# Convolution of one channel half moved to VectorE, and a selection table built from 32 columns, in the projections of a state-space layer

**Profile.** One profiled execution on the slowest core, in us unless ns is written; L12 is line 12 of the kernel. 1 busy time (PEld: TensorE's weight loads), 2 busy tenths in 40 slices (PEclk: granted clock), 3 DMA queues, 4 the chain that ended last, 5 costly groups with the idle time before them and its releaser, 6 DMA issues. The chain is left out here.

```text
span 1390.2 us, 25183 instructions
## 1 busy us (share of the span) xinstructions
PE 1105.0 (79%) x8349; PEld 715.7 (51%) x8349; DVE 887.8 (64%) x2979; ACT 680.5 (49%) x1260; POOL 575.9 (41%) x745
## 2 busy tenths in 40 slices
PE   8977777778198553399937999859986999899998
PEld 3322222336198553399925777624334777654545
DVE  3499899986455455477559888643958777850200
ACT  2686666644044301132217888628655888642221
POOL 6489889863634315444426344020014555100000
PEclk9989999999589865599969999969996999999999
DMA  2999000001422207211020000020002000000000
GB/s 61 158 190 174 0 1 0 0 1 44 156 63 60 88 6 226 57 45 46 32 69 2 3 2 2 2 57 1 1 0 86 3 3 3 3 1 0 15 0 16
DMA packets 80456, 58.31 MB, mean 42 GB/s; under 512 B 14043, under 2 KB 69221, under 8 KB 80326
## 3 DMA queue, kind: packets, MB, share of 16 engines
q1 hardware_dynamic: 74630, 45.20, 15.6%
q0 software_dynamic: 4544, 9.38, 1.9%
q10 hardware_dynamic: 1152, 2.10, 0.4%
HBM read 28.13 MB, written 28.52 MB: 41 GB/s over the span
## 5 line engine op out<-in xcount | busy, mean ns | idle before, releaser
L724 PE MATMUL bank<-hC,ident 128*128 128x512 f32 x256 | 130.2, 632 | 44.9 <-POOL hC L1005 42.7
L1005 POOL TENSOR_TENSOR hC<-h,Cs 128x1024 f32<-128x1024 f32 x64 | 150.6, 2353 | 36.8 <-DVE h L904 36.3
L904 DVE TENSOR_TENSOR_SCAN h<-bank,state,dBx 128x512 f32<-128x512 f32 x128 | 157.3, 1270 | 2.2
L1386 POOL DMA_INDIRECT moe_answers<-moe_yw,moe_xg x78 | 83.6, 1072 | 129.1 <-DVE moe_yw L1563 71.0
L2554 DVE CUSTOM_DVE_ANT_0 decay_below<-bank,decay_q_mask 128x256 bf16<-128x256 f32 x256 | 97.3, 419 | 23.4 <-PE bank L2366 22.4
L2554 DVE CUSTOM_DVE_ANT_0 window_below<-bank,window_q_mask 128x192 bf16<-128x192 f32 x256 | 80.4, 353 | 30.1 <-PE bank L2366 28.5
L724 PEld LDWEIGHTS bank<-hC,ident 128*128 128x128 f32 x256 | 45.1, 193 | 105.7 <-POOL hC L1005 67.6
L821 ACT ACTIVATE bank<-dt,A 128x512 f32<-128x512 f32 x128 | 83.2, 683 | 19.1 <-DVE h L904 17.5
L2494 ACT ACTIVATE decay_pb<-bank 128x512 f32<-128x512 f32 x128 | 76.2, 598 | 33.3 <-PE bank L2381 32.7
L1457 PE MATMUL bank<-moe_xgT,moe_wac 128*128 128x128 f32 x624 | 87.3, 286 | 6.4 <-issue 4.1
L1472 PE MATMUL bank<-moe_wd,moe_hT 128*128 x624 | 83.0, 278 | 5.7 <-DVE moe_hT L1550 2.7
(11 more groups left out here) (481 smaller groups left out, 2840.8 us busy)
## 6 DMA issues: line engine op xcount, KB each, us to landing
moe_slots<-blank SPq DMA_DIRECT2D x16, 1040.0 KB, 17.7
moe_xg<-moe_slots SPq DMA_DIRECT2D x78, 65.0 KB, 1.9
moe_wa<-in_moe_w SPq DMA_DIRECT2D x2, 2048.0 KB, 9.6
moe_back<-moe_answers SPq DMA_DIRECT2D x8, 256.0 KB, 5.6
moe_back<-moe_answers ACTq DMA_DIRECT2D x8, 256.0 KB, 5.7
moe_wu<-in_moe_wu SPq DMA_DIRECT2D x1, 2048.0 KB
deep_w<-in_deep_w SPq DMA_DIRECT2D x3, 512.0 KB
moe_answers<-moe_yw,moe_xg POOLq DMA_INDIRECT x78, 2.5
```

What stands on the lines that cost most here:

```text
L724: last = nc.tensor.matmul(sum_bank(hh)[:], k.ident[:], hC[:, u % 2, hh, :], start=(n == 0), stop=(n == NS - 1))
L904: v.tensor_tensor_scan(h[:, u % 2, hh, :], decay_bank(u, hh)[:], dBx[:, u % 2, hh, :], state[:, n, hh:hh + 1], ALU.mult, ALU.add).then_inc ...
L1005: g.tensor_tensor(hC[:, u % 2], h[:, u % 2], Cs[:, u % 2, None, :].to_broadcast([P, H, CW]), ALU.mult).then_inc(q_hC, 1)
L1386: nc.gpsimd.indirect_dma_start(answers, bass.IndirectOffsetOnAxis(index, 0), yw[:, i % NY, :], None)\
```

**Old kernel.**

| what | before |
| --- | --- |
| median of 3 runs | 1393.71 us (1391.81 to 1393.86) |
| profiled execution, its own time | 1391.92 us |
| its span | 1390.2 us |
| TensorE busy | 1105.0 us (79%) |
| VectorE busy | 887.8 us (64%) |
| ScalarE busy | 680.5 us (49%) |
| GpSimd busy | 575.9 us (41%) |

**Reference program.**

```python
def _mamba(x, in_proj_w, conv_w, conv_b, x_proj_w, dt_proj_w, ...):
    xz = x @ in_proj_w
    xi, z = jnp.split(xz, 2, axis=-1)
    xc = lax.conv_general_dilated(xi.transpose(0, 2, 1), conv_w, padding=[(D_CONV - 1, 0)],
                                  feature_group_count=D_INNER, ...)      # D_CONV = 4
    xc = _silu(xc + conv_b[None, :, None]).transpose(0, 2, 1)
    x_dbl = xc @ x_proj_w
    dt, Bm, Cm = jnp.split(x_dbl, [DT_RANK, DT_RANK + D_STATE], axis=-1)
    dt = jax.nn.softplus(dt @ dt_proj_w + dt_proj_b)
    ...
    def step(h, inp):
        dA = jnp.exp(dt_t[..., None] * A)
        h = dA * h + dt_t[..., None] * B_t[:, None, :] * x_t[..., None]
        y = jnp.sum(h * C_t[:, None, :], axis=-1)
        return (h, y)
```

**Change tried.** The second half of the channels is projected by one matmul per chunk. ScalarE copies the result to `xi` (the buffer of `k.xnT`), VectorE convolves it in four operations, and ScalarE applies Silu to that. The first half stays as it was. GpSimd selects in `chosen` (128 x 32) instead of `sel` (128 x 4096), and ScalarE spreads it to `sel` in four operations, two in each of the first two rounds. A DMA loads the second half's taps by channel. GpSimd's own normalisation of two chunks waits for the last convolution.

```diff
-        cwr = sb("cwr", [1, KC * DI])
+        cwr = sb("cwr", [1, KC * P])
+        cw1 = sb("cw1", [P, KC])
+        chosen = sb("chosen", [P, BC])
+        xi = k.xnT
+        conv = dBx[:, :, 0, :]
...
+                sp.dma_start(cw1[:], t["conv_wT"][:, P:2 * P].rearrange("k d -> d k")).then_inc(w_cv, 16)
...
-            g.memset(sel[:], 0.0).then_inc(m_z, 1)
+            g.memset(chosen[:], 0.0).then_inc(m_z, 1)
...
-                g.affine_select(out=sel[:], in_=sel[:], compare_op=ALU.not_equal, fill=1.0, base=-32 * part,
-                                pattern=[[-1, BC], [0, P]], channel_multiplier=1).then_inc(m_sel, 1)
+                g.affine_select(out=chosen[:], in_=chosen[:], compare_op=ALU.not_equal, fill=1.0, base=-32 * part,
+                                pattern=[[-1, BC]], channel_multiplier=1).then_inc(m_sel, 1)
...
             pool.wait_ge(s_rs, 3)
+            pool.wait_ge(s_cv, KC * C)
...
+            def convolve(c):
+                acc = conv[:, c % 2, :]
+                wait(dve, s_xc, H * (c - 2) + 2 if c >= 2 else 0)
+                if c == 0:
+                    dve.wait_ge(w_cv, 16)
+                dve.wait_ge(s_xic, c + 1)
+                v.tensor_scalar(acc, xi[:, cols(c)], cw1[:, KC - 1:KC], None, ALU.mult).then_inc(s_cv, 1)
+                for d in range(1, KC):
+                    a = d if c == 0 else 0
+                    dve.wait_ge(s_cv, KC * c + d)
+                    v.scalar_tensor_tensor(out=acc[:, a:CW], in0=xi[:, c * CW + a - d:(c + 1) * CW - d],
+                                           scalar=cw1[:, KC - 1 - d:KC - d], in1=acc[:, a:CW], op0=ALU.mult, op1=ALU.add)\
+                        .then_inc(s_cv, 1)
...
-            for n in range(2):
-                dve.wait_ge(s_cw, n + 1)
-                two = slice(n * KC // 2, (n + 1) * KC // 2)
-                v.tensor_tensor(taps_w[:, two, :], bank[4 + n][:].rearrange("p (k d) -> p k d", d=DI),
-                                inw[:, None, 0:DI].to_broadcast([P, KC // 2, DI]), ALU.mult).then_inc(s_tw, 1)
+            dve.wait_ge(s_cw, 1)
+            v.tensor_tensor(taps_w[:, :, 0:P], bank[4][:].rearrange("p (k d) -> p k d", d=P),
+                            inw[:, None, 0:P].to_broadcast([P, KC, P]), ALU.mult).then_inc(s_tw, 1)
...
             normalise(1)
+            convolve(0)
             dve.wait_ge(w_xp, 16 * 6)
             for c in range(last_c):
                 if c + 2 < C:
                     normalise(c + 2)
+                convolve(c + 1)
...
-                for n in range(2):
-                    nc.tensor.matmul(bank[4 + n][:], k.ones[0:1, :], cwr[:, n * CW:(n + 1) * CW], start=True, stop=True)\
-                        .then_inc(s_cw, 1)
+                nc.tensor.matmul(bank[4][:], k.ones[0:1, :], cwr[:], start=True, stop=True).then_inc(s_cw, 1)
...
             def taps(c):
+                pe.wait_ge(s_tev, c + 1)
+                wait(pe, s_xic, c)
+                nc.tensor.matmul(bank[1][:], inw[:, P:2 * P], xpad[:, PAD + c * CW:PAD + (c + 1) * CW], start=True, stop=True)\
+                    .then_inc(s_xi, 1)
                 if c == 0:
-                    pe.wait_ge(s_tw, 2)
-                pe.wait_ge(s_tev, c + 1)
-                for hh in range(H):
-                    wait(pe, s_xc, H * (c - 1) + hh + 1 if c else 0)
-                    for j in range(KC):
-                        last = nc.tensor.matmul(bank[hh][:], taps_w[:, j, hh * P:(hh + 1) * P],
-                                                xpad[:, c * CW + j:c * CW + j + CW], start=(j == 0), stop=(j == KC - 1))
-                    last.then_inc(s_in, 1)
+                    pe.wait_ge(s_tw, 1)
+                wait(pe, s_xc, H * (c - 1) + 1 if c else 0)
+                for j in range(KC):
+                    last = nc.tensor.matmul(bank[0][:], taps_w[:, j, 0:P], xpad[:, c * CW + j:c * CW + j + CW],
+                                            start=(j == 0), stop=(j == KC - 1))
+                last.then_inc(s_in, 1)
...
+            def spread_sel(a, b):
+                act.wait_ge(m_sel, 3)
+                nc.scalar.activation(sel[:, a:b, :], chosen[:, a:b, None].to_broadcast([P, b - a, P]), ACT.Copy)\
+                    .then_inc(s_sel, 1)
+
+            def take_xi(c):
+                act.wait_ge(s_xi, c + 1)
+                nc.scalar.activation(xi[:, cols(c)], bank[1][:], ACT.Copy).then_inc(s_xic, 1)
+
+            def take_conv(c):
+                act.wait_ge(s_cv, KC * (c + 1))
+                nc.scalar.activation(xc[:, 1, cols(c)], conv[:, c % 2, :], ACT.Silu, bias=cb[:, 1:2]).then_inc(s_xc, 1)
...
             take_turned(0)
+            take_xi(0)
             act.wait_ge(w_xp, 16 * 6)
             take_taps(0)
             take_turned(1)
             take_gate(0)
+            take_conv(0)
             for c in range(last_c):
+                take_xi(c + 1)
                 take_taps(c + 1)
                 if c + 2 < C:
                     take_turned(c + 2)
                 take_gate(c + 1)
+                take_conv(c + 1)
+                if c < 2:
+                    spread_sel(16 * c, 16 * c + 8)
+                    spread_sel(16 * c + 8, 16 * c + 16)
                 if c:
                     take_middle(c - 1)
                     take_rates(c - 1)
...
-                    pe.wait_ge(m_sel, 3)
+                    pe.wait_ge(s_sel, 4)
```

More of the change, by code:

```diff
@@ L320, in mamba @@
         x_in = [k.sem(f"x_in{c}") for c in range(C)]
-        w_in, w_xp, w_out = k.sem("w_in"), k.sem("w_xp"), k.sem("w_out")
+        w_in, w_xp, w_out, w_cv = k.sem("w_in"), k.sem("w_xp"), k.sem("w_out"), k.sem("w_conv")
         c_zero, c_id, c_more, c_warm = (k.sem("c_" + n) for n in ("zeroed", "ident", "more", "warm"))
@@ L330, in mamba @@
         dt_bank = lambda c, hh: bank[5 + hh] if c < last_c else bank[hh]
+        s_xi, s_xic, s_cv, s_sel = (k.sem("m_" + n) for n in ("xi", "xi_taken", "conv", "sel_spread"))
         s_bc, s_hi, s_lr, s_r1, s_mid, s_r2, s_lo = (k.sem("m_" + n) for n in ("bc", "hi", "lr", "rt1", "mid", "rt2", "lo"))
@@ L389, in project_sync @@
                 x_chunk(0)
-                sp.dma_start(cwr[:], t["conv_wT"].rearrange("(o k) d -> o (k d)", o=1)).then_inc(w_in, 16)
+                sp.dma_start(cwr[:].rearrange("o (k d) -> o k d", k=KC),
+                             t["conv_wT"][:, 0:P].rearrange("(o k) d -> o k d", o=1)).then_inc(w_in, 16)
                 sp.dma_start(inw[:], t["in_proj_w"]).then_inc(w_in, 16)
@@ L638, in take_turned @@
                                      scale=g1[:]).then_inc(s_tev, 1)
-            def take_taps(c):
[L641 to L644, removed]
+            def spread_sel(a, b):
[5 more added lines that the diff above has]
+                nc.scalar.activation(xi[:, cols(c)], bank[1][:], ACT.Copy).then_inc(s_xic, 1)
+            def take_taps(c):
+                act.wait_ge(s_in, c + 1)
+                nc.scalar.activation(xc[:, 0, cols(c)], bank[0][:], ACT.Silu, bias=cb[:, 0:1]).then_inc(s_xc, 1)
+            def take_conv(c):
+                act.wait_ge(s_cv, KC * (c + 1))
+                nc.scalar.activation(xc[:, 1, cols(c)], conv[:, c % 2, :], ACT.Silu, bias=cb[:, 1:2]).then_inc(s_xc, 1)
             def take_gate(c):
```

**Predicted.** The prediction took TensorE to bound the projections. Some 13 us saved there, less 1 us of waiting for rows and 5.5 us of queueing, gave 6.5 us gained and 1387.2 us, range 1382.5 to 1392.0 us.

**Outcome.** About level: a run takes 0.34% less time than it did.

| | before | after |
| --- | --- | --- |
| median of 19 runs each | 1392.94 us (1389.9 to 1397.3) | 1387.97 us (1382.95 to 1391.38) |
| ratio after to before | | 0.9966 (95% interval 0.9956 to 0.9976) |
| profiled execution, its span | 1390.2 us | 1389.7 us |
| TensorE busy | 1105.0 us | 1093.6 us |
| first matmul of the scan starts | 64.67 us | 56.94 us |

The kernel is 5.0 us faster by the medians; the interval is 3.3 to 6.1 us (0.24% to 0.44% of 1392.94). The two spans differ by only 0.5 us: one execution of each is a poor measure, as the runs of one kernel are up to 8.4 us apart. The positions inside the projections are a better one.

The account below looks back on a forecast made before the run.

Parts of the forecast that it names:

- the plain projections that came in: In the projections on TensorE: one plain projection per chunk comes in, costing 3.7 us.
- the spreading of the taps: Ahead of the projections' matmuls: it halves from 3.7 us, and about 1.2 us of that stands ahead of the first transposes.
- the sum: Over the projections: some 13 us saved, minus 1 us of waiting and 5.5 us of queueing, so 6.5 us gained.
- The halved tap products: In the projections on TensorE: half of the eight tap products per chunk go, about 15.4 us of 30.9 us.
- GpSimd's selection was beside the path: In the projections: ending GpSimd's selection frees VectorE's shared access and starts the table fills earlier, worth little.
- The strongest way to no gain: In each chunk: copy, convolution and activation exposed, about 15 us against the 13 saved; time 1395.5 us.
- The wait for the last normalised rows: In the last chunk: TensorE, which already waited 0.48 us, reaches this wait sooner with shorter taps, counted at about 1 us.
- The queueing on ScalarE and VectorE: Last round: ScalarE copies late, VectorE convolves after it, ScalarE waits before an already full tail; 5 to 6 us.
- The scan is shifted, not changed: Behind the projections: the scan only moves in time and is itself unchanged.
- TensorE's term: In the projections: fewer tap products, added plain projections and halved tap spreading together save some 13 us.

**Why the prediction was right, and where it was wrong.**

The forecast was 1387.2 us in a range of 1382.5 to 1392.0 us; the time is 1387.97 us, and the kernel is faster by 0.34%. The main cause is the one it named: TensorE bounded the projections and does less. In the kernel before, its matmuls paused for under 1.5 us in the 59.4 us between the first of them and the scan's first. Its tap products fell from 30.9 to 16.4 us, the plain projections that came in cost 5.1 us, and the spreading of the taps fell from 3.7 to 2.0 us, 11.1 us in all, where the sum had 13 us. Most of the difference is in the projections, for which 3.7 us was forecast: the first took 2.07 us where the last three took 1.02 us each. The halved tap products gave 14.5 instead of 15.4 us, the spreading 1.7 instead of 1.2 us. The scan's first operation came 6.50 us earlier, and the whole kernel is 5.0 us faster.

**The step that failed: "GpSimd's selection was beside the path; its end frees VectorE's shared access and starts the table fills earlier, worth little."** That was true of the kernel before: with the selection half alone the time stayed where it was (ratio 0.9997, interval 0.9982 to 1.0011). It isn't true once VectorE convolves. With the convolution alone and GpSimd selecting 4096 columns as before, VectorE's fused operations, which take 0.75 us beside an idle GpSimd, took 4.20 us each beside a selection, ScalarE waited 10.07 us for them, and the scan's first operation came 1.08 us later than before instead of 6.50 us earlier, 7.6 us between the two kernels. The collision is to be judged by these starts: that kernel took 1401.94 us against 1393.46 us, but some 7.4 of these 8.5 us are lost behind the scan, from a cause that stays open. So the two halves are worth more together than the sum of their parts: the selection half makes room for the convolution. The strongest way to no gain was seen in the wrong place too. It was said to be the exposed chain of copy, convolution and activation; in the trace of the change that chain is hidden but for a wait of 0.84 us, in the last round.

What blocks VectorE here is that its operations have both operands and the result in on-chip memory (SBUF). With the sums of the convolution kept in a bank, so that one operand and the result lay there, the same operations took 0.78 us each beside the same selections. That cured the collision and not the time: the scan started 2.1 us earlier than before, and the kernel was 4.9 us slower (1400.57 against 1395.68 us), again with the loss behind the scan. The Trainium skill's page "SBUF — State Buffer" (section "Who interferes with whom") says that a VectorE instruction with two inputs in SBUF contends with a GpSimd instruction that reads SBUF, and that the order of issue decides which of the two blocks. The trace agrees, 4.20 us with both operands there and 0.78 us with one, though the result had moved as well, and no run moves one of them alone.

**The wait for the last normalised rows** was counted at about 1 us, on the reading that TensorE already waited 0.48 us for them. Those 0.48 us were idle time of the weight loads; the matmuls had not paused. Like for like, the weight loads' wait went to 2.34 us and the matmuls' to 1.51 us, so the term is 1.5 us. Its cause was right in part: with the selection's spreads done at the start instead of in the rounds the matmuls waited 1.01 us, so 0.5 us came from the spreads and not from shorter taps.

**The queueing on ScalarE and VectorE** was put at 5 to 6 us; the trace has 2.9 us. Of these, 1.7 us is TensorE's wait for ScalarE's last step sizes ahead of the scan (2.02 instead of 0.34 us), and it is the queue that was forecast: in the last round ScalarE copies the bank at 43.24 us, VectorE convolves after it, and ScalarE waits 0.84 us for that before its full tail. Spreads done at the start, where ScalarE idles, take away part of it: in that run the scan's first operation came 2.5 us earlier, 0.5 us of it from an earlier start of TensorE. The other 1.2 us is one that the forecast didn't see: GpSimd's normalisation and additions now wait for the last convolution and run in the tail, where the sign change of 32 columns took 1.59 instead of 0.18 us, so that from the scan's first matmul to its first operation it is 4.37 instead of 3.14 us. Moving the sign change away didn't help, as the next operation, with two operands in memory, was held for 1.44 us more instead (2.65 against 1.21 us). A last 0.7 us is no queueing: TensorE's first matmul, which waits for a load, started at 5.95 instead of 5.25 us, and over all profiles it starts between 5.19 and 5.95 us. With 1.5 us for the rows, these leave 6.0 of the 11.1 us, where the gain at the scan was 6.5 us; the busy times of TensorE's groups overlap at their edges, so the sum is no finer than that.

**The scan is shifted, not changed.** Right: a gain of 6.50 us at its first operation is 6.21 us at its last. What the forecast lacked is that untouched stages behind it may cost something else: the first feed-forward matmuls took 5.40 instead of 3.70 us at a granted clock of 0.81 instead of 1.00, and 5.13 us or more in all six kernels run with the change or a part of it. The wait at a branch on a loaded flag was 6.1 instead of 3.1 us; it was 5.9 us or more in each of the five kernels with a convolution on VectorE and 3.1 us in all three profiles without; TensorE's branch instruction itself took over 3 us there, against 0.46 us. Why the clock fell and the branch took longer stays open. These two would leave less than the measured 5.0 us; against a second profile of the kernel before the end is 3.70 us earlier. The rest is within what executions of one kernel differ by (8.4 us between its fastest and slowest), and I can't assign it. The forecast lay close partly by luck: at the scan, TensorE's term was 1.9 us too large and the queueing term some 2.6 us, the wait for the rows 0.5 us too small, and the later start and the 1.5 us lost behind the scan were not in it.

**What to carry to other kernels.**

An engine that is off the path is so for the work that stands beside it now. Before moving work to VectorE, look at what GpSimd runs in the same stretch, and at whether the new operations work in on-chip memory alone; if so, count each at up to the length of the GpSimd instruction beside it, or put an operand and the result in a bank. Here operations with two operands there took 4.20 instead of 0.75 us, and one with a single operand 1.59 instead of 0.18 us. Moving an operation out of such a collision only helps if the next one doesn't meet it. Judge such a change first where it acts: a scan that started 2.1 us earlier stood in a kernel that was 4.9 us slower.

**What the runs showed of the hardware.**

- Three fused VectorE operations took 12.67 us beside three GpSimd selections of 12.56 us, against 2.33 us without and 2.34 us with the sums in a bank: each VectorE operation was held for the rest of one selection.
- A VectorE operation with one operand, of 32 columns in on-chip memory, was held too: 1.59 instead of 0.18 us beside GpSimd's additions. The same page of the Trainium skill, "SBUF — State Buffer", counts `tensor_scalar` among the operations that can take the shared port pair; the trace agrees. With its result in a bank, a one-operand multiplication of 512 columns took 0.74 us in the midst of a selection and wasn't held.
- The wait at a branch in the last third of the kernel, some 860 us behind the changed stage, was 3.1 us in three profiles and 5.9 to 6.4 us in the five of kernels whose stream for TensorE is shorter; TensorE's branch instruction took 0.46 us in the former and 3.12 to 3.58 us in the latter.
